# Loads on two queues, mixing as full products, the final pass on ScalarE and GpSimd, and a last chunk handled in halves

### What is the reference?

```python
# cross attention by autocorrelation: 16 heads of 8 features
Q, K, V = heads(_layernorm(x) @ wq), heads(ctx @ wk), heads(ctx @ wv)
corr = irfft(rfft(Q) * conj(rfft(K)))               # over the 64 tokens
top_vals, top_idx = jax.lax.top_k(corr, 4)
w = softmax(top_vals)
out = sum(w[..., i, None] * roll(V, by=top_idx[..., i] % 8) for i in range(4))   # rolled within the 8 features
x = x + out @ wo
# feed-forward block with quantised activations and weights
h = bit_linear(_layernorm(x), w1)                   # x in 8 bits per token, w1 in {-1, 0, 1}
h = silu(depthwise_conv1d(h, conv_w, conv_b))       # 3 taps over the tokens, 512 channels
x = x + bit_linear(h, w2)                           # h in 8 bits per token, w2 in {-1, 0, 1}
```

### What does the change do?

- Opening: SyncE and ScalarE both issue loads, in another order; VectorE quantises `w1` and `w2` in tasks spread over its first steps, and TensorE turns them and ScalarE copies them later.
- Mixing: four products with a 128-row output per chunk, over values stored with zeros for the other side, in place of eight with 64 rows; the mixing matrix has half the columns.
- Softmax: one operation on `above_s` is gone.
- Final pass: ScalarE scales the second product, GpSimd adds the residual; before, VectorE did both. GpSimd also forms `out_unit`.
- Chunks above 12: hidden tiles alternate between `bank45` and `bank01`, and the second product goes to `bank3`.
- Last chunk: its two tiles pass through peak, scale and rounding one after the other; TensorE turns them, VectorE writes the integers and finishes.
- The order of tasks is another on every engine.

```diff
+LAST = CHUNKS - 1
 X2_RING = 6
 BEHIND = 4
+TAIL = 12
...
+        v_side = sb("v_side", [128, 2, NB, 2, L])
...
+        mixT = sb("mixT", [128, 2, NB, 64])
...
+        def turned_bank(t):
+            return bank2[:, :] if t == 0 else bank45[:, 0]
+        def hid_bank(c):
+            return bank01 if c.number > TAIL and (c.number - TAIL) % 2 else bank45
+        def hid_tile(c, j):
+            return hid_bank(c)[:, j // 2, j % 2 * TOK:(j % 2 + 1) * TOK]
+        def out_bank(c):
+            return bank3 if c.number > TAIL else bank67[:, 1]
...
+            def finish(c):
+                if c.number == LAST:
+                    return
+                pool.wait_ge(s_ffn, c.number + 1)
+                if c.has(2):
+                    pool.wait_ge(out_stored[c.slot], 16 * c.turn)
+                pool.tensor_tensor(res[:, c.slot], ffn_s[:, c.slot], x2[:, c.number % X2_RING], ALU.add).then_inc(s_out, 1)
...
+            def unit_out(c):
+                if c.number == LAST:
+                    return
+                pool.tensor_scalar(out_unit[:, c.slot], unit2_s[:, c.slot], w_base[:, 1:2], None, ALU.mult).then_inc(s_out_unit, 1)
...
+                for task, lag in ((round_x, 5), (spread, 3), (quant_x, 5), (quant_h, 7), (variances, 0), (roots, 0),
+                                  (unit_out, 7), (order_wv, 0), (norm2, 4), (finish, 8), (prob, 2), (hit, 2),
+                                  (hit_pairs, 2), (roll_sum, 2), (near_heads, 2)):
...
-                vec.tensor_scalar(above_s[:, c.slot], half_tanh[:, c.slot], 1.0, None, ALU.add)
...
-                vec.tensor_tensor(grow_s[:, c.slot].rearrange("p b i -> p (b i)"), above_s[:, c.slot], inv_below_s[:, c.slot],
-                                  ALU.mult).then_inc(s_grow, 1)
+                vec.tensor_scalar(grow_s[:, c.slot].rearrange("p b i -> p (b i)"), inv_below_s[:, c.slot], 2.0, -1.0,
+                                  ALU.mult, ALU.add).then_inc(s_grow, 1)
...
+            def last_scales():
+                for t in range(NT):
+                    at = slice(t, t + 1)
+                    dve.wait_ge(s_last_hT, t + 1)
+                    vec.tensor_reduce(am2[:, LAST_SLOT, at], bank67[:, t], AX.X, ALU.max,
+                                      apply_absolute_value=True).then_inc(s_last_am, 1)
+                    dve.wait_ge(s_last_am, t + 1)
+                    vec.tensor_scalar(unit2_s[:, LAST_SLOT, at], am2[:, LAST_SLOT, at], CLIP, 1.0 / QMAX, ALU.max,
+                                      ALU.mult).then_inc(s_last_unit, 1)
+                    dve.wait_ge(s_last_unit, t + 1)
+                    vec.reciprocal(scale2_s[:, LAST_SLOT, at], unit2_s[:, LAST_SLOT, at]).then_inc(s_last_scale, 1)
...
+            def last_integers(t):
+                dve.wait_ge(s_last_turned, t + 1)
+                vec.tensor_scalar(hqT[:, LAST_SLOT, t], turned_bank(t).rearrange("p (j n) -> p j n", j=JT), -ROUND, 1.0,
+                                  ALU.add, ALU.mult).then_inc(s_last_hqT, 1)
+            def last_finish(t):
+                dve.wait_ge(s_last_out_ps, t + 1)
+                vec.scalar_tensor_tensor(res[:, LAST_SLOT, t], bank01[:, t, 0:D], out_unit[:, LAST_SLOT, t:t + 1],
+                                         x2[:, LAST % X2_RING, t], ALU.mult, ALU.add).then_inc(s_last_out, 1)
...
-                vec.tensor_scalar(out_unit[:, c.slot], unit2_s[:, c.slot], w_base[:, 1:2], None, ALU.mult).then_inc(s_out_unit, 1)
-            def finish(c):
-                dve.wait_ge(s_out_ps, c.number + 1)
-                if c.has(2):
-                    dve.wait_ge(out_stored[c.slot], 16 * c.turn)
-                for t in range(NT):
-                    last = vec.scalar_tensor_tensor(res[:, c.slot, t], bank67[:, 1, t * D:(t + 1) * D], out_unit[:, c.slot, t:t + 1],
-                                                    x2[:, c.number % X2_RING, t], ALU.mult, ALU.add)
-                last.then_inc(s_out, 1)
...
+                for task, lag in ((lags, 11), (below, 11), (inv_below, 11), (center_wq, 0), (stats1, 8), (grow, 11),
+                                  (weight_bases, 10), (shift, 11), (peak2, 15), (total, 11), (same, 11), (unit2, 15),
+                                  (inv_total, 11), (scale_taps, 12), (scale2, 15), (peak1, 13), (conv_left_4, 14),
+                                  (spectrum, 10), (unit1, 13), (scale1, 13), (weight_sums, 9), (conv_right_4, 14),
+                                  (quant_w1, 11), (turn_near, 11), (conv_left_5, 14), (residual, 12),
+                                  (conv_right_5, 14), (stats2, 12), (quant_w2, 10), (largest, 10), (moments1, 8),
+                                  (moments2, 12), (drop, 10)):
...
+            last_integers(0)
+            last_integers(1)
+            dve.wait_ge(s_last_out_unit, 1)
+            dve.wait_ge(out_stored[LAST_SLOT], 16 * (LAST // 2))
+            last_finish(0)
+            last_finish(1)
...
+            sc.dma_start(tab[:, T_ID:T_ID + 128], table[:, T_ID:T_ID + 128]).then_inc(s_ident, 16)
+            sc.dma_start(wq_s[:, :], wq).then_inc(s_wq_in, 16)
+            sc.dma_start(wk_s[:, :], wk).then_inc(s_wk_in, 16)
+            sc.dma_start(tab[:, 0:T_ID], table[:, 0:T_ID]).then_inc(s_table, 16)
+            sc.dma_start(tab[:, T_ID + 128:T_COLS], table[:, T_ID + 128:T_COLS]).then_inc(s_table, 16)
             act.wait_ge(s_const, CONSTS)
+            sc.copy(warm[:, :], round_s[:, :])
...
-                sc.copy(vT[:, c.slot], bank2[:, 0:TOK]).then_inc(s_v, 1)
+                for side in range(2):
+                    rows = slice(side * L, (side + 1) * L)
+                    last = sc.copy(v_side[rows, c.slot, :, side], bank2[rows, 0:TOK].rearrange("p (b l) -> p b l", b=NB))
+                last.then_inc(s_v, 1)
...
+            def unscale(c):
+                if c.number == LAST:
+                    return
+                act.wait_ge(s_out_unit, c.number + 1)
+                act.wait_ge(s_out_ps, c.number + 1)
+                for t in range(NT):
+                    last = sc.activation(ffn_s[:, c.slot, t], out_bank(c)[:, t * D:(t + 1) * D], ACT.Copy, scale=out_unit[:, c.slot, t:t + 1])
+                last.then_inc(s_ffn, 1)
...
+                for task, lag in ((unscale, 8), (silu_product, 6), (copy_w1T, 4), (copy_w2T, 4), (silu, 6),
+                                  (tanh_drop, 2), (copy_taps_T, 5), (xq_T, 5), (q_k, 1), (mixed, 3),
+                                  (middle_tap_4, 5), (q_spectrum, 1), (round_h, 6), (middle_tap_5, 5), (v, 1), (xc, 0)):
...
+            def turn_w1(c):
+                if not c.has(1):
+                    for j in range(JV):
+                        last = tr(bank67[:, 0, j * 128:(j + 1) * 128], w1_q[:, j], ident)
+                    last.then_inc(s_w1T_ps, 1)
...
-                    at = slice(b * L, (b + 1) * L)
-                    by_side = mixT[:, c.slot, b].rearrange("p (h s d) -> p s d h", s=2, d=DH)
-                    for side in range(2):
-                        last = mm(bank3[side * L:(side + 1) * L, at], vT[:, c.slot, at], by_side[:, side], start=True, stop=True)
+                    last = mm(bank3[:, b * L:(b + 1) * L], v_side[:, c.slot, b].rearrange("p n l -> p (n l)"),
+                              mixT[:, c.slot, b].rearrange("p (h d) -> p d h", d=DH), start=True, stop=True)
...
-                if c.has(1):
-                    pe.wait_ge(s_silu, c.number)
-                for t in range(NT):
-                    last = tr(bank45[:, 1, t * 128:(t + 1) * 128], xq[:, c.slot, t], ident)
+                if c.number == TAIL + 1:
+                    pe.wait_ge(s_spec, CHUNKS)
+                elif c.has(1):
+                    freed = c.number - 1 if c.has(TAIL + 2) else c.number
+                    pe.wait_ge(s_silu, freed)
+                for t in range(NT):
+                    last = tr(hid_bank(c)[:, 1, t * 128:(t + 1) * 128], xq[:, c.slot, t], ident)
...
-                pe.wait_ge(s_hr, min(c.number + OUT_BEHIND + 1, CHUNKS))
+                if c.number > TAIL:
+                    pe.wait_ge(s_x2, CHUNKS)
+                else:
+                    pe.wait_ge(s_hr, c.number + OUT_BEHIND + 1)
                 if c.has(1):
-                    pe.wait_ge(s_out, c.number)
+                    pe.wait_ge(s_ffn, c.number)
                 for t in range(NT):
                     at = slice(t * 128, (t + 1) * 128)
                     for j in range(JT):
-                        last = mm(bank67[:, 1, at], hqT[:, c.slot, t, j], w2T[:, j], start=j == 0, stop=j == JT - 1)
+                        last = mm(out_bank(c)[:, at], hqT[:, c.slot, t, j], w2T[:, j], start=j == 0, stop=j == JT - 1)
...
+                for task, lag in ((project, 49), (xc_T, 46), (output, 53), (corr, 47), (q_and_k, 46), (mixed, 48),
+                                  (xq_T, 50), (turn_w1, 48), (h_T, 51), (hidden_4, 50), (dft, 46), (hidden_conv, 50),
```

(124 more changed lines are left out.)

152 lines of the change are left out of this document (75 added, 77 removed).

### What did one profiled run look like?

One profiled execution on the slowest core, in us unless ns is written; L12 is line 12 of the kernel. 1 busy time (PEld: TensorE's weight loads), 2 busy tenths in 40 slices (PEclk: granted clock), 3 DMA queues, 4 the chain that ended last, 5 costly groups with the idle time before them and its releaser, 6 DMA issues.

```text
span 195.8 us, 4168 instructions
## 1 busy us (share of the span) xinstructions
PE 167.9 (86%) x1308; PEld 142.2 (73%) x1308; DVE 162.7 (83%) x770; ACT 117.4 (60%) x258; POOL 121.3 (62%) x272
## 2 busy tenths in 40 slices
PE   6679677998999999999999999999999967848312
PEld 6559456877887979797979797979798756646201
DVE  1566678697999999999999999999999989855621
ACT  0332544468768686868686868686858557463420
POOL 3010656885796868686878787877767786650220
PEclk9756999999999999999999999999999999988975
DMA  5801022111034232343326342516140404503212
GB/s 159 212 1 42 17 80 80 46 37 55 3 30 107 55 106 63 103 61 103 93 70 64 100 109 57 121 45 108 29 111 0 109 0 107 84 0 80 71 47 70
DMA packets 36773, 13.88 MB, mean 71 GB/s; under 512 B 19088, under 2 KB 36624, under 8 KB 36752
## 3 DMA queue, kind: packets, MB, share of 16 engines
q1 hardware_dynamic: 36752, 13.62, 30.0%
HBM read 7.32 MB, written 2.10 MB: 48 GB/s over the span
## 4 chain that ended last, share of the span: by engine, by line
PE 73%; DVE 7%; ACT 6%; issue 4%; POOL 4%; DMA 3%; SPq 2%; POOLq 1%; DVEq 0%
PE bank L809 10%; PE bank L768 9%; PE bank L822 9%; PE bank L789 7%; PE bank L776 7%; PE bank L752 7%; PE bank L831 6%; PE bank L760 5%; PE bank L740 4%; PE bank L796 3%; PE bank L842 3%; PE bank L804 2%; DMA hqT<-hq 1%; DMA wo_s<-in_L_xattn_wo 1%; DVE y L572 1%
## 5 line engine op out<-in xcount | busy, mean ns | idle before, releaser
L660 ACT ACTIVATE y<-bank,conv_bias,taps 128x256 f32<-128x256 f32 x48 | 25.4, 562 | 17.3 <-PE bank L822 11.0
L686 ACT ACTIVATE hr<-bank,round_s,scale_s 128x512 f32<-128x512 f32 x32 | 23.0, 774 | 2.9 <-DVE scale_s L598 2.9
L809 PE MATMUL bank<-xqT,w1T 128*128 128x256 f32 x96 | 24.0, 387 | 0.0
L399 POOL TENSOR_SCALAR hq<-hr 128x1024 bf16<-128x1024 f32 x16 | 16.7, 1043 | 11.7 <-ACT hr L686 11.7
L591 DVE TENSOR_REDUCE am<-bank 128x2 f32<-128x1024 f32 x16 | 19.5, 1218 | 4.9 <-PE bank L831 4.9
L822 PE MATMUL bank<-xqT,w1T_tap 128*128 128x256 f32 x96 | 23.3, 378 | 0.0
L768 PE MATMUL bank<-qk,tab 64*128 64x256 f32 x128 | 19.1, 419 | 4.0 <-ACT qk L639 4.0
L566 DVE SCALAR_TENSOR_TENSOR y<-bank,taps,y 128x252 f32<-128x252 f32 x48 | 21.1, 466 | 1.7 <-ACT y L660 1.5
L842 PE MATMUL bank<-w2T,hqT 128*128 128x128 bf16 x128 | 10.3, 226 | 12.5 <-issue 9.4
L822 PEld LDWEIGHTS bank<-xqT,w1T_tap 128*128 128x128 f32 x96 | 18.2, 190 | 2.5
L572 DVE SCALAR_TENSOR_TENSOR y<-bank,taps,y 128x252 f32<-128x252 f32 x48 | 19.8, 467 | 0.0
(11 more groups left out here) (96 smaller groups left out, 424.8 us busy)
## 6 DMA issues: line engine op xcount, KB each, us to landing
x_in<-in_x SPq DMA_DIRECT2D x16, 128.0 KB, 2.5
ctx_in<-in_ctx SPq DMA_DIRECT2D x16, 128.0 KB, 2.5
x_res<-in_x SPq DMA_DIRECT2D x16, 128.0 KB, 2.6
result<-res SPq DMA_DIRECT2D x16, 128.0 KB, 2.2
w_in<-in_L_ffn_w SPq DMA_DIRECT2D x2, 256.0 KB, 3.6
hqT<-hq SPq DMA_TRANSPOSE x16, 2.7
tab<-in_table SPq DMA_DIRECT2D x1, 232.0 KB, 3.2
wq_s<-in_L_xattn_wq SPq DMA_DIRECT2D x1, 64.0 KB, 3.1
```

What stands on the lines that cost most here:

```text
L660: last = sc.activation(y[:, c.slot, j], hid_tile(j), ACT.Identity, bias=conv_bias[:, j:j + 1], scale=taps[:, j, 1:2])
L686: last = sc.activation(hr[:, c.slot, t], bank67[:, t], ACT.Identity, bias=round_s[:, 0:1], scale=scale2_s[:, c.slot, t:t + 1])
L809: last = mm(hid_tile(j), w1T[:, j], xqT[:, c.slot, :, 1:L + 1], start=True, stop=True)
```

### How fast was the old version?

| what | value |
|---|---|
| median of 3 runs (lowest, highest) | 197.69 us (197.4, 198.47) |
| the profiled execution: time, span in its trace | 197.59 us, 195.8 us |
| PE busy | 167.9 us, 86% of the span |
| DVE busy | 162.7 us, 83% |
| POOL busy | 121.3 us, 62% |
| ACT busy | 117.4 us, 60% |

### Faster or slower?

New time over old: 0.9592, so faster.

The kernel after takes 190.36 us, the median of 4 runs (188.44 to 195.27), against 197.83 us for the kernel before (197.4 to 198.47). The ratio is 0.9592, with a 95% interval of 0.9537 to 0.9648: about 8 us faster, where 15.7 were forecast, and outside the range of 176 to 189. The profiled execution took 188.44 us, with a span of 186.7 us, and is the fastest of the four.

A forecast was written before the change was run, and what follows sets the result against it. TensorE, with no gap (20.00 of 20 us busy), was taken to bound the middle, and waits through several engines both ends. Sum: 197.7 - 4.5 - 2 - 3 - 6 = 182.2 us, called 182; range 176 to 189 us.

The forecast's parts named there:

- Opening, forecast 4.5 us: Before the full pipeline: loading chunk 0's needs first and moving weight transposes later saves 4.5 us together.
- the earlier products: Opening: with chunk 0's data loaded first on its own queue, the query and key products start about 2 us earlier.
- the moved weight transposes: Opening: weight transposes moved into later steps, where TensorE still has gaps, save another 2 to 3 us.
- Middle, forecast 2 us: Full chunks: mixing as eight pieces takes 0.84 us for 1.02, saving 0.18 us a chunk, 2 us over about eleven.
- Drain, forecast 3 us: Last chunks: alternating banks saves about 1.5 us on each of two chunks, so 3 us.
- End, forecast 6 us: Rounding to last product: TensorE transposes and a VectorE copy replace 4.63 us issue, 2.73 us DMA and GpSimd's pass; saves 6 us.
- The way to slower: Middle: ScalarE or GpSimd holds up TensorE, step grows 9.5 to 10.6 us, costing 17.6 us, about 200 us; slower 0.03.

### Why was the prediction half right: the direction held, the size did not?

The measured gain is about 8 us (ratio 0.9592), and its main cause is the opening: loads that bring chunk 0's data first, together with a TensorE list that no longer puts the weights' quantisation ahead of that chunk. With the old loads put back into the kernel after, the kernel took 199.21 us, ratio 1.0025, so that all of the gain was gone; the spectrum products of chunk 4 (counted from 0) then started at 45.35 us for 35.77. The new loads alone, in the kernel before, brought nothing (199.94 us, ratio 1.0146; chunk 4's spectrum products at 41.86 us for 41.68), because the mean of `w1` and `w2` still stood ahead of the first projections and came at 9.0 us. The second cause is the end, with 3.6 of the 9.1 us between the two traces.

- **Opening, forecast 4.5 us, measured 4.2 us** at the large activation of chunk 1 on ScalarE (55.27 us before, 51.12 after), and 5.9 us at chunk 4's spectrum products. The spectrum products have also moved forward within each step: from those of chunk 10 to its activation lie 43.77 us, where 41.32 lay before. So they make the opening look better and the drain worse by some 2.5 us. The forecast had the earlier products (2 us forecast, 2.05 us measured, 8.43 to 6.38) and the moved weight transposes. It missed TensorE's rate, so that its nearness in size is partly luck. The kernel before ran at a granted clock of 0.50, the 1.2 GHz level, from 7.4 to 17.7 us after an idle stretch, and its first spectrum took 2.08 us; at the 2.4 GHz level it takes 1.13. Six dummy products in that idle stretch alone gave the kernel before 2.6 us (194.39 us, ratio 0.9869).
- **Middle, forecast 2 us, measured 0.3 us.** The step that failed is that eight full mixing pieces would cost what eight correlation pieces cost, 0.84 us; they cost 0.95, where the sixteen had cost 1.02. The rest was nearly all given back in the other products: the query and key products, which now read `wq` and `wk` in strides, take 0.95 us for 0.89, and the correlation 0.89 for 0.84; the tap products, which now follow the spectrum products, take 1.49 us for 1.29, while the values product, which followed mixing before, takes 0.43 for 0.63, and the projection 0.44 for 0.50. A chunk takes 9.50 us for 9.52. That the strided reading causes the 0.06 us and the 0.11 us was not tried.
- **Drain, forecast 3 us, measured about 1 us**: from chunk 11's activation to chunk 15's 31.32 us, for 32.37. The step that failed is that one chunk follows the other in 7.5 us "because both use the same banks", so that a second pair saves 1.5 us a chunk. The wait for the banks was there, and it went: the transposes of a chunk's inputs waited 0.50 us for the activation of the chunk before, and now start 0.56 us ahead of it. But the chunks follow each other in 7.39 and 7.13 us at full rate, for 7.53 and 7.50. In TensorE's list the hidden tiles still stand behind the transposes of the activation of the chunk before, and so behind that activation (hidden tiles at 163.83 us, activation at 161.62). With the hidden tiles moved ahead of those transposes, the next list closed the ring: VectorE, which takes a chunk's peak ahead of the next chunk's taps, waited 6.1 to 6.7 us a chunk for them, and the kernel took 202.78 us, ratio 1.019, part of it at the lower rate. With a single pair of banks put back the kernel took 194.5 us, ratio 0.9677 (0.9589 to 0.9765), about 1.7 us more than with two, with overlapping intervals. What a change of all three lists would give stays open.
- **End, forecast 6 us, measured 3.6 us** (13.1 to 9.5 us from the start of the last activation to the end). The step that failed counted a 4.63 us stretch of "issue" as a wait between rounding and the last product. It is where the chain changed chunks: GpSimd had finished chunk 14 and stood idle 4.67 us until chunk 15 had been transposed, its peak taken and its values rounded, work that the change keeps. What really was replaced, from the end of rounding to the product, took 3.9 us and takes 2.9, for the eight transposes run at a granted clock near 0.5 and take 2.11 us. Handling the tiles in halves gave more: rounding starts 2.69 us after the activation's start for 3.77, takes 0.79 us ahead of the first transposes for 1.45, and the last product with the final pass takes 1.0 us for 1.7. What is left, the store, gave 0.2 us. With the last chunk treated whole the stretch from the last activation to the end took 15.2 us, in an execution that was at the lower rate from 183 us on.
- **The way to slower**, a step of 10.6 us from a fuller ScalarE and GpSimd, did not occur: they rose to 16.67 and 16.78 of 20 us, and TensorE kept its 20.00 of 20 us in the middle.

The median has one more part. Kernels with the new opening do not always get the full rate. Of four whose opening instructions are the same, the profiled executions had chunk 4's spectrum products at 35.67 and 35.77 us in two and at 41.01 and 42.67 us in the other two, with the first two spectra 2.08 us long each in both of these. In an execution of the latter kind the opening gains little or nothing over the 41.68 us of the kernel before. The kernel after takes 188.44 to 195.27 us, against 197.4 to 198.47 for the kernel before; that its openings differ in this way is likely, but only its fastest run has a trace.

### What carries over to other kernels?

Early loads pay only if the consuming engine's list lets their user run first: here neither half of the opening's change worked alone. Before counting a stretch of "issue" in a chain of waits as a wait, look at which chunk the rows on its two sides belong to. Before freeing one buffer, follow the wait through every engine's list: the next entry can wait for the same thing (TensorE's transposes of the activation), and behind it an entry of another engine (VectorE's peak ahead of its taps). When the order within a step changes, measure the parts of a pipeline by more than one landmark: here one of them made a gain of 1 us look like a loss of 1.3.

### What did the runs show of the hardware that was not expected?

TensorE's rate in the opening is decided by small differences, and is a large part of the result: the same four products from 6.38 us on took 0.68 us in the kernel after and 1.19 us in the one that differs from it only by a single pair of banks in the drain. The granted clock in the rows does not show it there. It reads 1.00 from 10 to 30 us in the kernel with one pair of banks, whose spectra took 2.08 us until past 20 us; the lengths of like instructions had to be used. The Trainium skill, "TensorE: Matmul & The Clock Gate", in its section "Seeing it yourself", warns that the clock events of a trace have been seen to be unreliable; by that warning, the trace agrees.

A product over full 128-column weights whose moving side is read in strides (mixing, 64 columns) took 0.95 us for eight pieces, against 0.89 for the correlation's eight in the same chain and 1.02 us for sixteen half-width ones in the kernel before: halving the number of products saved 7%, not half.
